# Expert choice by ranked indices: one-hot matrices from index rows and columns, kept norm statistics, two banks for the last products

**Profile.** How to read it: one execution, slowest core, us unless ns; L and a number is a source line. 1 busy time by engine, 2 the same in 40 slices (tenths; PEclk the granted TensorE clock), 3 DMA queues, 4 the chain that set the end, 5 groups by cost and what they waited for, 6 DMA issues and landing times.

```text
span 1784.8 us, 42322 instructions
## 1 busy us (share of the span) xinstructions
PE 1600.8 (90%) x10257; PEld 1331.5 (75%) x10257; DVE 1438.4 (81%) x5688; ACT 996.5 (56%) x2626; POOL 1051.6 (59%) x1937
## 2 busy tenths in 40 slices
PE   6999999999999989999998888882799999999997
PEld 4999999998888755555554677771688888888886
DVE  4999999998899779999999799988666666666652
ACT  1655555555687656666666677750544444444441
POOL 2766676666788647777777666651544444444430
PEclk8999999999999989999999999995999999999999
DMA  3211111110000000000000000000000000000000
GB/s 86 87 30 30 30 30 30 30 30 11 1 0 0 0 1 1 0 0 0 0 0 0 1 0 0 0 1 0 1 18 15 18 14 17 14 17 14 17 14 26
DMA packets 49662, 26.10 MB, mean 15 GB/s; under 512 B 3106, under 2 KB 49099, under 8 KB 49612
## 3 DMA queue, kind: packets, MB, share of 16 engines
q1 hardware_dynamic: 48536, 25.15, 4.9%
q10 hardware_dynamic: 1076, 0.37, 0.1%
HBM read 17.41 MB, written 8.09 MB: 14 GB/s over the span
## 4 chain that ended last, share of the span: by engine, by line
PE 66%; DVE 22%; issue 6%; ACT 3%; DVEq 1%; POOL 1%; DMA 0%; ACTq 0%; POOLq 0%
PE bank L621 6%; PE bank L653 6%; PE bank L912 6%; PE bank L887 6%; PE bank L754 4%; PE bank L901 4%; PE bank L879 4%; PE bank L639 3%; PE bank L643 3%; PE bank L663 3%; DVE E_xl L1615 3%; PE bank L923 3%; PE bank L706 3%; PE bank L761 3%; ACT narrow L1052 2%
## 5 line engine op out<-in xcount | busy, mean ns | idle before, releaser
L557 POOL TENSOR_TENSOR narrow<-E_P,gates 124x488 f32<-124x488 f32 x128 | 126.0, 1005 | 176.9 <-PE bank L923 176.9
L1052 ACT ACTIVATE narrow<-bank,narrow 124x128 f32<-124x128 f32 x512 | 146.3, 374 | 110.8 <-PE bank L761 110.8
L1645 DVE TENSOR_SCALAR wide<-bank,cols 128x244 f32<-128x244 f32 x128 | 60.5, 472 | 153.0 <-PE bank L887 153.0
L462 POOL TENSOR_TENSOR narrow<-narrow,mhalf 124x2 f32<-124x2 f32 (+1 forms) x192 | 163.7, 853 | 15.0
L1128 ACT ACTIVATE narrow<-bank,cols 128x244 f32<-128x244 f32 x256 | 104.7, 460 | 117.0 <-PE bank L879 117.0
L754 PE MATMUL bank<-wx,narrow 128*124 128x512 f32 x256 | 128.0, 623 | 26.5 <-DVE wvo L1459 26.5
L653 PEld LDWEIGHTS bank<-wide 128*124 128x124 f32 x1024 | 122.9, 189 | 34.1 <-issue 29.3
L460 POOL TENSOR_TENSOR narrow<-narrow,epsilon 124x2 f32<-124x2 f32 (+1 forms) x192 | 58.6, 305 | 151.2 <-DVE narrow L1234 148.4
L1147 ACT COPY wide<-bank 122x496 f32<-122x496 f32 x128 | 67.2, 575 | 125.3 <-PE bank L923 125.3
L491 POOL TENSOR_TENSOR wide<-wide,narrow 124x512 f32<-124x512 f32 x128 | 130.3, 1039 | 9.3 <-DVE narrow L1284 9.2
L887 PE MATMUL bank<-narrow,w 128*128 128x244 f32 x512 | 129.7, 376 | 2.6 <-DVE wide L1645 2.6
(11 more groups left out here) (234 smaller groups left out, 4732.3 us busy)
## 6 DMA issues: line engine op xcount, KB each, us to landing
wide<-in_x_dram SPq DMA_DIRECT2D x64, 64.0 KB
wide<-in_x_dram SPq DMA_DIRECT2D x64, 62.0 KB
out_dram<-h SPq DMA_DIRECT2D x64, 62.0 KB
wide<-in_x_dram SPq DMA_DIRECT2D x64, 61.5 KB
out_dram<-h SPq DMA_DIRECT2D x64, 61.5 KB
w<-in_L_ffn_W_dram SPq DMA_DIRECT2D x1, 1024.0 KB
wide<-in_L_ffn_beta_w_dram SPq DMA_DIRECT2D x1, 512.0 KB
wx<-in_L_ffn_expert_w_dram SPq DMA_DIRECT2D x1, 512.0 KB
```

The source lines that it names most:

```text
L462: nc.gpsimd.tensor_tensor(rstd, ve, mhalf[0:ve.shape[0], 0:ve.shape[1]], ALU.pow).then_inc(r_sem, 1)
L557: nc.gpsimd.tensor_tensor(E_PG[0][:, c], E_P[s][:, c, :, :], gate.unsqueeze(2).broadcast_to([P, E, K]), ALU.mult).then_inc(e_PG, 1)
L1052: last = fn(C_t[:, c, e, :], bank[4 + 2 * c][0:P, e * D:(e + 1) * D], ACT.Copy, scale=C_c[s][:, c, E // 2 + e:E // 2 + e + 1])
```

**Old kernel.**

| | us |
|---|---|
| median of 3 runs (lowest, highest) | 1784.26 (1784.06, 1785.36) |
| profiled execution, own time | 1786.65 |
| its span in the trace | 1784.8 |
| PE busy | 1600.8 (90%) |
| DVE busy | 1438.4 (81%) |
| POOL busy | 1051.6 (59%) |
| ACT busy | 996.5 (56%) |

**Computes.**

```python
h = h + _L1_ffn_ref(_layernorm(h, axis=-1), L1_ffn_Wg, L1_ffn_W1, L1_ffn_b1, L1_ffn_W2, L1_ffn_b2)

def _L1_ffn_ref(x, Wg, W1, b1, W2, b2):      # 8 experts, hidden size 256, C = 2
    ...
    k = min(max(int(l * C / e), 1), l)        # 247 * 2 / 8 = 61 tokens per expert
    S = jax.nn.softmax(x @ Wg, axis=-1)
    St = jnp.swapaxes(S, 1, 2)
    G, I = jax.lax.top_k(St, k)
    ex = jnp.take_along_axis(x[:, None], I[..., None], axis=2)
    hmid = jax.nn.gelu(jnp.einsum('bekh,ehf->bekf', ex, W1) + b1[None, :, None, :], approximate=False)
    out = jnp.einsum('bekf,efh->bekh', hmid, W2) + b2[None, :, None, :]
    vals = G[..., None] * out
    new_x = jnp.zeros_like(x).at[jnp.arange(b)[:, None, None], I].add(vals)
    return new_x
```

**Modification.** The ranking part keeps the maxima of all rounds in rank order, asks for their indices (`max_index`) and drops the prefix sum. A slot is now a token's rank. Indices and gates, each written twice side by side, go through TensorE transposes into columns (`slotcol`), and the indices also go to device memory as rows (`idxrows`). Phase e reads a row of indices back to all partitions (`E_ix`, four buffers) and compares it with the partition's token number to make `E_P`; GpSimd compares the index columns with a row of token numbers and multiplies by the gates, so that `E_PT` is made directly. A pair of experts now takes 2 x 64 slots of which 61 are used, and `E_vt` is filled with zeros once. Phase d stores mean and reciprocal root of every sequence (`X_mean`, `X_rstd`), and phase e no longer computes them. The second down product of a step writes bank 1. The diff, cut to its core:

```diff
...
+        X_mean = sb("X_mean", [P, N, C])
+        X_rstd = sb("X_rstd", [P, N, C])
         gates = sb("gates", [P, C, N * E])
-        slots = sb("slots", [P, C, N * E])
+        slotcol = sb("slotcol", [128, 2, N, NB])
+        T_ix = [sb(f"T_ix{s}", [128, KP], U32) for s in range(2)]
+        idxrows = nc.dram_tensor("idxrows", (N, E * K), F32).ap()
...
-        T_m8 = [piece(128, 8) for _ in range(2)]
-        T_pos = [piece(128, T) for _ in range(2)]
-        T_id = [piece(128, TP) for _ in range(2)]
-        T_one = piece(128, T)
+        T_m8 = [piece(128, KP) for _ in range(2)]
+        T_if = [piece(128, 2, KP) for _ in range(2)]
+        T_gf = [piece(128, 2, KP) for _ in range(2)]
...
-        E_PT = [piece(KB, C, NB, P) for _ in range(8)]
+        E_PT = [piece(128, NB, TP) for _ in range(2)]
         E_xe = [piece(D, E, Q4, K) for _ in range(2)]
...
+            for g in range(NG):
+                rows_g = min(GB, N - g * GB) * E
+                sp.wait_ge(t_id, g + 1)
+                sp.dma_start(idxrows[g * GB:g * GB + rows_g // E, :].rearrange("b (e k) -> (b e) k", k=K),
+                             T_if[g % 2][0:rows_g, 0, 0:K]).then_inc(t_row[g % 2], 16)
+            for s in range(min(NG, 2)):
+                sp.wait_ge(t_row[s], 16 * ((NG - s + 1) // 2))
+            sp.wait_ge(t_slot, NG)
...
+                if is_live(t, N):
+                    wait(sp, e_P, C * (t - IXB + 1))
+                    sp.dma_start(E_ix[r % IXB], rows(idxrows[t], P)).then_inc(e_ix[r % IXB], 16)
...
-                    root(b, D_mv2[s][:, :, 1], D_ve2[s], D_rstd2[s], d_ve2, d_rstd2, d_mv2, d_x2)
+                    pool.wait_ge(d_mv2, b + 1)
+                    nc.gpsimd.tensor_copy(X_mean[:, b], D_mv2[s][:, :, 0])
+                    root(b, D_mv2[s][:, :, 1], D_ve2[s], X_rstd[:, b], d_ve2, d_rstd2, d_mv2, d_x2)
...
-                if is_live(t, N):
-                    s = r % 2
-                    root(t, E_mv[s][:, :, 1], E_ve[s], E_rstd[s], e_ve, e_rstd, e_mv, e_x)
-
-                    wait_apart(pool, e_P, C * (t + 1), c_set)
-                    wait(pool, e_PT, C * t)
-                    for c in range(C):
-                        gate = gates[:, c, E * t:E * t + E] if isinstance(t, int) else gates[:, c, bass.ds(t * E, E)]
-                        nc.gpsimd.tensor_tensor(E_PG[0][:, c], E_P[s][:, c, :, :],
-                                                gate.unsqueeze(2).broadcast_to([P, E, K]),
-                                                ALU.mult).then_inc(e_PG, 1)
-            walk(pool, N, LEADE, UE, 0, phase_e)
+                if isinstance(t, int) and t == 0:
+                    pool.wait_ge(t_slot, NG)
+                b = t - 8
+                if is_live(b, N):
+                    wait(pool, e_O, b - 1)
+                    col = E_col[(r - 8) % 2]
+                    wait(pool, e_PT, NB * (b - 1))
+                    nc.gpsimd.tensor_copy(col, slotcol[:, :, b, :]).then_inc(e_col, 1)
+                    wait_apart(pool, e_col, b + 1, c_set)
+                    for k in range(NB):
+                        nc.gpsimd.tensor_scalar(E_PT[(r - 8) % 2][:, k, :], tokenrow[:, :], col[:, 0, k:k + 1],
+                                                col[:, 1, k:k + 1], ALU.is_equal, ALU.mult).then_inc(e_PT, 1)
+            walk(pool, N, LEADE, UE, 8, phase_e)
...
-                    wait(pe, e_v, u * 2 + k)
+                    wait(pe, e_v, u * 2 + k - 1)
                     for f in range(FC):
-                        last = mm(bank[5][:, 0:Q4 * K], w2[:, e0 + k, f, :], E_hm[k][:, f, :],
+                        last = mm(bank[5 if k == 0 else 1][:, 0:Q4 * K], w2[:, e0 + k, f, :], E_hm[k][:, f, :],
...
                 b = t - 9
                 if is_live(b, N):
                     pe.wait_ge(e_vt, b + 1)
+                    pe.wait_ge(e_PT, NB * (b + 1))
                     wait(pe, e_o, b)
                     for c in range(C):
                         for k in range(NB):
-                            last = mm(bank[7][0:P, c * D:(c + 1) * D], E_PT[(r - 9) % 8][:, c, k, :], E_v[:, k, :],
+                            last = mm(bank[7][0:P, c * D:(c + 1) * D], E_PT[(r - 9) % 2][:, k, c * P:(c + 1) * P], E_v[:, k, :],
                                       start=(k == 0), stop=(k == NB - 1))
                     last.then_inc(e_O, 1)
...
-                b = t - 1
-                if is_live(b, N):
-                    for c in range(C):
-                        pe.wait_ge(e_PG, C * b + c + 1)
-                        wait(pe, e_PTe, C * (b - 1) + c + 1)
-                        for k in range(NB):
-                            last = tr(bank[1 + c][0:KB, k * P:(k + 1) * P],
-                                      E_PG[0][:, c, 2 * k:2 * k + 2, :].rearrange("p e k -> p (e k)"),
-                                      ident[0:P, 0:P])
-                        last.then_inc(e_PT, 1)
...
-                if is_live(b, N):
-                    wait(act, e_O, b - 7)
-                    for c in range(C):
-                        act.wait_ge(e_PT, C * b + c + 1)
-                        copy(E_PT[(r - 1) % 8][:, c].rearrange("p n k -> p (n k)"), bank[1 + c][0:KB, 0:NB * P])\
-                            .then_inc(e_PTe, 1)
...
-            v.memset(T_one, 1.0)
             for s in range(2):
-                v.memset(T_id[s], -1.0)
+                v.memset(T_if[s], -1.0)
+                v.memset(T_gf[s], 0.0)
                 v.memset(T_s[s], LOWEST).then_inc(t_set, 1)
-            dve.wait_ge(t_set, 2)
+                v.memset(E_vt[s], 0.0).then_inc(t_set, 1)
+            dve.wait_ge(t_set, 4)
...
+                ranked = bank[2 + g % 2][:, 0:2 * 128].rearrange("p (c b k w) -> p c b k w", c=2, k=NB, w=2)
+                for w in range(2):
+                    part = slice(w * KP, (w + 1) * KP)
+                    for c in range(2):
+                        last = v.tensor_copy(slotcol[part, c, g * GB:g * GB + n, :], ranked[part, c, 0:n, :, w])
+                last.then_inc(t_slot, 1)
...
+                    eight = slice(8 * k, 8 * k + 8)
                     for g, s, n in pair:
                         if k == 0:
                             dve.wait_ge(t_cp, g + 1)
                         else:
                             dve.wait_ge(t_own[s], done[s])
                         src = T_s[s] if k == 0 else T_w[s]
-                        v.max(T_m8[s][0:n], src[0:n, 0:T]).then_inc(t_own[s], 1)
+                        v.max(T_m8[s][0:n, eight], src[0:n, 0:T]).then_inc(t_own[s], 1)
                         done[s] += 1
-                    if k == rounds - 1 and short < 8:
-                        for g, s, n in pair:
-                            dve.wait_ge(t_own[s], done[s])
-                            v.memset(T_m8[s][0:n, short:], LOWEST).then_inc(t_own[s], 1)
-                            done[s] += 1
                     for g, s, n in pair:
                         src = T_s[s] if k == 0 else T_w[s]
                         dve.wait_ge(t_own[s], done[s])
-                        v.match_replace(T_w[s][0:n], T_m8[s][0:n], src[0:n], CHOSEN).then_inc(t_own[s], 1)
+                        v.max_index(T_ix[s][0:n, eight], T_m8[s][0:n, eight], src[0:n, 0:T]).then_inc(t_own[s], 1)
                         done[s] += 1
+                    if k < rounds - 1:
...
-                    v.tensor_scalar(T_w[s][0:n, 0:T], T_w[s][0:n, 0:T], CHOSEN, None, ALU.is_equal)\
-                        .then_inc(t_own[s], 1)
-                    done[s] += 1
...
-                    v.tensor_tensor_scan(T_pos[s][0:n], T_one[0:n], T_w[s][0:n, 0:T], 0.0, ALU.mult, ALU.add)\
-                        .then_inc(t_own[s], 1)
-                    done[s] += 1
...
+                    v.tensor_copy(T_if[s][0:n, :, 0:K], T_ix[s][0:n, 0:K].unsqueeze(1).broadcast_to([n, 2, K]))
+                    v.tensor_copy(T_gf[s][0:n, :, 0:K], T_m8[s][0:n, 0:K].unsqueeze(1).broadcast_to([n, 2, K]))\
+                        .then_inc(t_id, 1)
...
-                    measure(chunks(h[:, t]), E_st[s], e_bn)
...
-                    condense(t, chunks(h[:, t]), E_st[s], E_mv[s], e_bn, e_mv)
+                    dve.wait_ge(e_ix[r % IXB], dma_count(t, r % IXB, IXB, 16))
                     for c in range(C):
                         wait(dve, e_X, t - 1)
-                        wait(dve, e_PG, C * (t - 1))
-                        no = slots[:, c, E * t:E * t + E] if isinstance(t, int) else slots[:, c, bass.ds(t * E, E)]
-                        v.tensor_tensor(E_P[s][:, c, :, :], slotno[:, :].unsqueeze(1).broadcast_to([P, E, K]),
-                                        no.unsqueeze(2).broadcast_to([P, E, K]), ALU.is_equal).then_inc(e_P, 1)
-                    normalise(t, chunks(h[:, t]), chunks(E_x[s]), E_mv[s], E_rstd[s], e_rstd, e_x)
+                        v.tensor_scalar(E_P[s][:, c, :, :].rearrange("p e k -> p (e k)"), E_ix[r % IXB],
```

(122 more changed lines are left out.)

**Estimate beforehand.** The prediction took TensorE to pace the expert-choice stage's steady rounds. Its sum was 1784 - 57 - 20 - 5 + 12 + 4 - 6 + 4, about 1716 us; it predicted 1714 us, range 1685 to 1742.

**After the run.** Run time went down by 4.3%.

| | before | after |
|---|---|---|
| median, us (lowest, highest; 4 runs each) | 1784.30 (1784.06, 1785.36) | 1708.01 (1705.45, 1709.22) |
| ratio after / before, 95% interval | | 0.9569 (0.9553 to 0.9586) |
| profiled execution, own time / span | 1786.65 / 1784.8 | 1708.81 / 1707.0 |
| PE, DVE, POOL, ACT busy in the span | 90, 81, 59, 56% | 90, 80, 68, 54% |

The account below looks back on a forecast made before the run.

Parts of the forecast that it names:

- TensorE paces the steady round: Expert-choice stage: TensorE sets the pace, idling 0.62 us of an 8.13 us round while waiting for VectorE's `E_xl` subtraction.
- Steady rounds of about 7.1 us, 57 us off: Expert-choice stage: 0.85 us from the transposes plus some of the 0.62 us wait, 1.03 us over about 55 rounds.
- the wait for `E_xl`: Steady round: TensorE's 0.62 us idle; only some would be saved, as GpSimd may still be working when `E_xl` comes.
- The second bank lets the last down product start at once: Steady round: with two banks the last down product starts without waiting for an eviction; no separate size given.
- First rounds 10.5 us apart, some 6 after, 20 us off: Start of the expert-choice stage: chain through GpSimd loses root, gate products and transposes; five rounds give about 20 us.
- The ranking costs 12 + 4 - 6, about 10 us more, and the detour of the indices through memory 4: Ranking on VectorE: 32 index searches +12 us, `E_vt` fill +4, dropped scan -6; index rows' memory trip delays start 4.
- The later ramp and the tail give 5: Ramp after the first rounds and end of the kernel: together 5 us less.
- The way to slower, builds of over 2.2 us each: GpSimd's four builds per batch make its round about 9.2 us and pace the stage: about 1,840 us; slower 0.04.

**Why the prediction came out right, and where its steps were off.**

The main cause is that the steady rounds of the last stage (a round runs from one gather product to the next) fell from 8.10 to 6.65 us: 54 of them gave 78.4 us, where the whole span lost 77.8; all else adds up to nothing. Two things made this, shown by single edits.

First, GpSimd no longer multiplies two tensors. In the kernel before, VectorE's two-tensor subtraction into `E_xl` (the second part of what is gathered) had a median of 1215 ns, held up by GpSimd's two-tensor gate product: of 64 subtractions 61 began within it, and each of these ended 0.28 us after it. TensorE waited for `E_xl`. With that product alone made one-source, and nothing else changed but the left-out gate factor and a tiny addition ahead of it, the kernel before took 1749.86 us in place of 1784.96: `E_xl` took 0.42 us in the steady rounds and the round 7.51. The instruction changed with the source (`tensor_scalar` for `tensor_tensor`), and no run tells these two apart.

Second, the transposes left TensorE and the second down product got its own bank; in the steady rounds only the two together gain. With eight unread transposes put back into the changed kernel it took 1752.15 us, with one bank 1767.24, with both 1763.44, and the round was 7.5 us in all three. A down product is an expert's second matrix product; in one bank of PSUM, TensorE's output memory, the second one must wait until VectorE has evicted the first (copied it out). That takes about as long as eight transposes (from the first down product to the second 1.64 us with the wait and 1.67 us with the transposes; with neither, both are through in 1.65 us). In the kernel before, the transposes stood just there and hid the eviction; taking them away without the second bank bares it.

Point by point:

- *TensorE paces the steady round.* Right: eight transposes put back into the changed kernel cost 0.84 us of each round; with them VectorE is busy for 53% of the time, GpSimd for 73% and TensorE for 98%.
- *Steady rounds of about 7.1 us, 57 us off.* Too small: 6.65 us and 78.4 us off. The failing step is the wait for `E_xl`. The prediction gave back only some 0.18 us of it a round, since GpSimd might still be working when `E_xl` comes; the one-source product alone gave 0.59. GpSimd was working, from 1501.44 to 1506.45 us, but `E_xl` in its midst took 0.45 us. What counts is not whether GpSimd works but on what: its builds read one tensor, and no `E_xl` took more than 0.56 us. Beside that, the forecast took the wait at its recorded 0.62 us; the stretch from the last up product (an expert's first matrix product) ahead of it to the gather product went from 1.61 us (1505.38 to 1506.99) to 0.85 us (1509.99 to 1510.84), 0.76 less, since the modelled end of a matmul hides a part of the gap. About one round in four had hardly any of it to give (TensorE waited 41 times in the 54 rounds, 24.1 us in all), so the mean is 0.59.
- *The second bank lets the last down product start at once.* Right, but no price was put on it. It is the condition of the transposes' 0.84 us: without it the kernel took 59 us more.
- *First rounds 10.5 us apart, some 6 after, 20 us off.* Wrong. The two gather products that were read from the chain of waits are two rounds apart: from the first, the chain goes on through the transposes, GpSimd and VectorE to the second, and leaves out the one between them, which the timeline before has:

```profile
1242.06 0.75 PE L901 MATMUL bank<-E_P,E_xh 124*128 124x488 f32 x1 [6.01 <-DVE E_xl L1615]
...
1247.16 0.49 PE L901 MATMUL bank<-E_P,E_xh 124*128 124x488 f32 x1 [1.49 <-DVE E_xl L1615]
...
1252.59 0.60 PE L901 MATMUL bank<-E_P,E_xh 124*128 124x488 f32 x1 [3.42 <-DVE E_xl L1615]
```

  So rounds of 5.1 and 5.4 us became rounds of 3.4 us, and five rounds, with the first one that holds an expert pair, gave 8.4 us. With the one-source product alone put into the kernel before, the five rounds took 26.22 us, so 2.4 of the 8.4 come with it; the rest isn't divided by any run.
- *The ranking costs 12 + 4 - 6, about 10 us more, and the detour of the indices through memory 4.* Near: 11.2 us (index searches with their loads 15.0, the fill 3.5, and less for what left) and 3.2 us. This serial part is the price of the change and was read well, because VectorE is busy nearly without a gap there, before and after (9.95 to 10.00 us of each 10 from 1210 to 1230 us).
- *The later ramp and the tail give 5.* Right: 4.6 and 0.4 us.
- *The way to slower, builds of over 2.2 us each.* It didn't happen: a build has a mean of 1.24 us, and GpSimd stays inside the round.

The total, 1708.01 us for 1714 (the terms add up to 1716), hides two errors that cancel in part: 21 us too little for the steady rounds, 12 us too much for the first ones. That the number came so near is in part luck. The rounds add up: 8.10 - 7.51 = 0.59 from GpSimd's exchanged product, 7.51 - 6.65 = 0.86 from transposes and bank.

What the kept norm statistics and ScalarE's lost copies are worth by themselves wasn't tried. In the steady rounds the runs leave nothing for them: the kernel before with the one-source product still computes and copies all this and takes 7.51 us a round, and the changed kernel with one bank and eight transposes does neither and takes 7.51 too. In the first rounds, where the chain ran through GpSimd's root, they may have.

**What to carry to other kernels.**

Before an instruction is taken off the pacing engine, look at what becomes ready while it runs: here a PSUM eviction had been hidden behind transposes, and only a second bank turned their removal into time. When VectorE and GpSimd run side by side, look at what GpSimd reads: a two-tensor operation on VectorE was stretched from 0.42 to 1.2 us by a two-tensor operation on GpSimd, while the one-tensor builds of the changed kernel, longer than it, left it at 0.56 or less. VectorE's one-tensor operations aren't safe either: in the first rounds of the kernel before, a normalisation (L1242) took 1.02 to 1.04 us within that product and 0.34 outside it. And read the distance of rounds from a timeline, not from a chain of waits, which need not pass through every round.

**What the hardware showed that was not expected.**

**What GpSimd holds up, and for how long.** GpSimd's two-source product held up the two-source subtraction of VectorE to its own end (1.22 us at most, ending 0.28 us after the product). The broadcast of the gates isn't needed for that: in an earlier stage of the kernel before, GpSimd's addition of two tensors without a broadcast (L525) stretched a two-source operation of VectorE (L1388) from 0.16 us to a median of 0.81, and it ended some 0.03 us after the addition each time. The one-source builds of the changed kernel held it up too, but only near their start. Where `E_xl` began 0.25 to 0.37 us into a build of 1.19 us, it ended 0.82 us after the build's start, up to 0.56 us long; where it began 0.54 us in, it took 0.41 to 0.42 us, as it does alone. So the hold lasts for an estimated 0.82 - 0.42 = 0.40 us of a build. With one bank `E_xl` mostly begins 0.08 us into a build: then it takes 0.42 us, and the build takes 1.48. The Trainium skill, "SBUF — State Buffer", section "Who interferes with whom", says that a VectorE instruction with two SBUF inputs contends with a GpSimd instruction that reads SBUF. This case's traces agree, for one-source instructions too, but the hold is as long as the GpSimd instruction only for the two-source product.

**The clock of the first rounds.** The unread transposes made the first rounds shorter. Times of the windows, busy time of PE, PEld, DVE, ACT and POOL with counts, the granted clock, DMA share and GB/s, first the changed kernel, then the one with transposes:

```profile
1258.00:1262.00 4.00, 2.00 (x4) 1.16 (x4) 1.71 (x5) 1.46 (x4) 0.56 (x1) 0.50 0.26 102
1262.00:1266.00 4.00, 2.00 (x4) 1.16 (x4) 2.01 (x6) 1.11 (x3) 0.00 (x0) 0.50 0.26 101
...
1270.00:1274.00 4.00, 4.00 (x15) 3.19 (x13) 0.81 (x3) 2.44 (x6) 0.00 (x0) 0.71 0.26 102
```

```profile
1258.00:1262.00 4.00, 3.37 (x21) 2.72 (x20) 2.30 (x7) 1.67 (x4) 0.46 (x1) 0.90 0.26 102
1262.00:1266.00 4.00, 3.43 (x22) 2.83 (x23) 2.82 (x9) 1.22 (x3) 0.00 (x0) 1.00 0.26 101
```

After the ranking, in which TensorE hardly works, the granted clock is 0.50, the 1.2 GHz level. With a pause in every round the changed kernel stays there until the experts begin at about 1269 us; with the transposes in the pauses it was 0.90 from 1258 to 1262 us and then 1.00, the 2.4 GHz level. Over the first five rounds that is worth 20.22 - 16.55 = 3.7 us here, with the transposes' own time already taken off.

**The end of the span.** In the last rounds of the changed kernel, without expert products, TensorE waits for GpSimd's builds, 1.50 and 2.53 us, and the granted clock falls with these pauses, from 1.00 (1690 to 1695 us) to 0.90 and, after 1700 us, 0.74; the last product takes 3.56 us for 1.98:

```profile
1694.24 1.98 PE L934 MATMUL bank<-narrow,wide 128*124 128x128 f32 x16 [1.50 <-POOL wide L579]
...
1699.19 3.56 PE L934 MATMUL bank<-narrow,wide 128*124 128x128 f32 x16 [2.53 <-POOL wide L579]
```

These waits eat what the second bank saves in the tail, where the kernel before has four waits of 0.66 us between the down products; so the stretch after the last gather product is 50.1 us for 50.5.
